# A graph network's attention scores, copied to all partitions by transfers instead of TensorE products

## The chip, the cores and the metric

The kernel runs on one core of one Trainium2 chip. The metric is the device time of one execution in microseconds, given as the median of the runs. Engines are named as the profile names them: PE is TensorE (its matmuls), PEld its weight loads, DVE is VectorE, ACT is ScalarE, POOL is GpSimd and SP is SyncE, which only issues transfers here. A "q" behind a name means the engine's own instruction queue.

## What is computed

The reference is a stack of graph networks and feed-forward blocks over 625 nodes with 768 features and 20000 edges. Two of its blocks, a GAT and a relational GAT with three relations, have two layers each, and each layer needs for every edge the score `leaky_relu(a_src[source] + a_dst[target])`, a softmax over the edges of each target, and a weighted sum of the sources' rows:

```python
h = (x @ W.T).reshape(n, heads, out_ch)
a_src = jnp.einsum('nhc,hc->nh', h, att_src)
a_dst = jnp.einsum('nhc,hc->nh', h, att_dst)
e = jax.nn.leaky_relu(a_src[src] + a_dst[dst], 0.2)
...
out = jax.ops.segment_sum(alpha[:, :, None] * h[src], dst, num_segments=n)
```

## The kernel before

The kernel works densely: the edges have been counted earlier into a matrix targets x sources, whose logarithms (`log_counts`) lie in memory, and each attention layer computes all 640 x 640 scores. The 625 nodes are padded to `NP = 640`, that is `T = 5` tiles of 128 partitions. Targets lie on partitions, sources along the free dimension. So the targets' scores are one number per partition, but the sources' scores are needed as a row of 640 numbers that is the same on all 128 partitions. That row, for each head (and relation), is `broad[:, j]`.

A layer is made of three such blocks in a row:

1. `Projection.run` (L507 on): TensorE multiplies the nodes with the weights; VectorE copies `values` (L605) and then `scores` (L611), which has 128 partitions x 5 tiles x (2 x heads) columns: the sources' scores first, then the targets'.
2. `spread` (L1496 to L1534), the function that is changed. TensorE transposes `scores` tile by tile into PSUM (L1512), ScalarE copies the result to `turned` (L1527, L1528), one row of 640 source scores on one partition for each column of `scores`. Then for each of the n rows TensorE multiplies `turned` with `pick[:, j]`, a matrix that is one on partition j and zero elsewhere (L1520), so that row j of `turned` comes out on all 128 partitions, in two halves of 320 columns. The products alternate between two pairs of PSUM banks, and ScalarE copies each pair to `broad[:, j]` (L1532). The matrices `pick` are made by VectorE at the block's start (L1507). SyncE and GpSimd have nothing in this block.
3. `attend` (L920 to L1121): SyncE loads `log_t`, a tile of 128 x 640 numbers for each relation and tile of targets (L952). GpSimd adds the target's score to `broad` (L966), VectorE applies the leaky relu (L989) and adds `log_t` (L993), ScalarE takes the exponential (L1052), TensorE transposes it (L1089) and multiplies it with the values (L1103).

`spread` is called four times in this order: with n = 8 rows (GAT, layer 1, eight heads), n = 1 (GAT, layer 2), n = 12 (relational GAT, layer 1: three relations with four heads) and n = 3 (its layer 2), 24 rows in all. `broad` is written in `spread` alone and read in `attend` alone, and `scores` has 2n columns, so before the change 2n rows are transposed.

The top of the program allocates tensors in the device's memory (L2495 on), some of which serve to pass numbers from one layout to another. One case that the prediction uses is `top_two` (L1765), where a tile `gatesT` of 32 x 640 is stored to memory after two copies on ScalarE (L1807, L1808), SyncE waits for its landing (L1821, L1822) and the block ends. The loads that repeat one row of memory for all partitions, written `partition_broadcast(P)`, are biases and norm parameters of 768 numbers: `row` (L1547), `affine` (L263, L264), `attn_row` (L469).

Of the kernel before, what the change touches and what calls it, by code (L numbers as in the profile page):

```python
# [6 lines left out]
ACT = mybir.ActivationFunctionType  # L7
F32 = mybir.dt.float32
# [6 lines left out]
P = 128  # L15
NODES = 625
T = (NODES + P - 1) // P
NP = T * P
# [5 lines left out]
HALF = NP // 2  # L24
# [76 lines left out]
def scratch(nc, m, ctx):  # L101

    m.stage += 1
    stage = m.stage
    return lambda name, shape, dt: ctx.enter_context(nc.sbuf_tensor(f"{name}_{stage}", shape, dt))
# [1389 lines left out]

def spread(nc, m, rows, n, broad):  # L1496

    total = rows.shape[2]
    t_ready, t_saved, o_ready, o_saved, ready = (m.c[k] for k in ("turned", "turned_saved", "mixed", "mixed_saved", "rows_ready"))
    with ExitStack() as ctx:  # L1500
        sb = scratch(nc, m, ctx)
        pick = sb("pick", [total, n, P], F32)
        turned = sb("turned_s", [total, NP], F32)
        with nc.Block() as block:  # L1504
            @block.vector
            def _(dve):
                nc.vector.tensor_copy(pick[:], m.ident[0:total, 0:n].unsqueeze(2).to_broadcast([total, n, P])).then_inc(ready.sem, 1)  # L1507

            @block.tensor
            def _(pe):  # L1510
                for t in range(T):
                    ins = nc.tensor.transpose(m.psum[0:total, t // 4, (t % 4) * P:(t % 4 + 1) * P], rows[:, t], m.ident[:])  # L1512
                ins.then_inc(t_ready.sem, 1)
                pe.wait_ge(ready.sem, ready.at(1))
                pe.wait_ge(t_saved.sem, t_saved.at(1))
                for j in range(n):
                    if j >= 2:
                        pe.wait_ge(o_saved.sem, o_saved.at(j - 1))
                    for c in range(2):
                        ins = nc.tensor.matmul(m.psum[:, 4 + 2 * (j % 2) + c, 0:HALF], pick[:, j], turned[:, c * HALF:(c + 1) * HALF],  # L1520
                                               start=True, stop=True)
                    ins.then_inc(o_ready.sem, 1)

            @block.scalar
            def _(act):
                act.wait_ge(t_ready.sem, t_ready.at(1))
                nc.scalar.activation(turned[:, 0:512], m.psum[0:total, 0, :], ACT.Copy)  # L1527
                nc.scalar.activation(turned[:, 512:NP], m.psum[0:total, 1, 0:P], ACT.Copy).then_inc(t_saved.sem, 1)  # L1528
                for j in range(n):
                    act.wait_ge(o_ready.sem, o_ready.at(j + 1))  # L1530
                    b = 4 + 2 * (j % 2)
                    nc.scalar.activation(broad[:, j].rearrange("p (c n) -> p c n", c=2), m.psum[:, b:b + 2, 0:HALF],  # L1532
                                         ACT.Copy).then_inc(o_saved.sem, 1)
        ready.close(1), t_ready.close(1), t_saved.close(1), o_ready.close(n), o_saved.close(n)  # L1534

def finish_rows(nc, m, rows, bias, turned=None, relu=False, onto=None, ahead=None):
# [39 lines left out]
def gat_block(nc, m, g):  # L1577
# [8 lines left out]
    with ExitStack() as ctx:  # L1586
        sb = scratch(nc, m, ctx)
        columns = sb("columns", [P, 8, NP], F32)
        out = sb("out", [P, T, 1024], F32)
        with ExitStack() as inner:  # L1590
            sb1 = scratch(nc, m, inner)
            values = sb1("values", [P, T, 1024], F32)
            scores = sb1("scores", [P, T, 16], F32)
            with ExitStack() as product:
                projection = scored(1, scratch(nc, m, product), values, scores)
                normalise(nc, m, m.X, m.H, m.eps5, turned=m.HT, ahead=projection)

                projection.run(m.HT, LogCounts(nc, m, scratch(nc, m, product), [0, 1, 2]))
            broad = sb1("broad", [P, 8, NP], F32)
            spread(nc, m, scores, 8, broad)  # L1600
            attend(nc, m, 1, 8, 128, [values], out, broad=broad, near=scores[:, :, 8:16], logs=(3,))
        values = sb("values", [P, T, D], F32)
        scores = sb("scores", [P, T, 2], F32)
        broad = sb("broad", [P, 1, NP], F32)
        with ExitStack() as product:
            projection = scored(2, scratch(nc, m, product), values, scores)
            finish_rows(nc, m, out, g["L1_gnn_b1"], turned=columns, relu=True, ahead=projection)
            projection.run(columns)
        spread(nc, m, scores, 1, broad)
        attend(nc, m, 1, 1, D, [values], m.H, broad=broad, near=scores[:, :, 1:2], logs=(3,))  # L1610
        finish_rows(nc, m, m.H, g["L1_gnn_b2"], onto=m.X)
# [128 lines left out]
def rgat_block(nc, m, g):  # L1740

    R = 3
    for layer, heads in ((1, 4), (2, 1)):
        W = g[f"L2_gnn_W{layer}"]
        with ExitStack() as ctx:
            sb = scratch(nc, m, ctx)
            values = [sb(f"values{r}", [P, T, D], F32) for r in range(R)]
            scores = sb("scores", [P, T, 2 * R * heads], F32)
            with ExitStack() as product:
                sb2 = scratch(nc, m, product)  # L1750
                jobs = [Job(W[r], values[r], merged=m.merged[f"L2_{layer}"][:, r], order="p (n h) -> p n h", sizes={"n": 2},
                            scores=lambda t, r=r: scores[:, t].rearrange("p (n r h) -> p n r h", n=2, r=R)[:, :, r]) for r in range(R)]
                projection = Projection(nc, m, sb2, jobs)
                if layer == 1:
                    normalise(nc, m, m.X, m.H, m.eps5, turned=m.HT, ahead=projection)
                else:
                    elu_rows(nc, m, m.H, bias=g["L2_gnn_b1"], turned=m.HT, ahead=projection)
                projection.run(m.HT)
            broad = sb("broad", [P, R * heads, NP], F32)
            spread(nc, m, scores, R * heads, broad)  # L1760
            attend(nc, m, R, heads, D // heads, values, m.H, broad=broad, near=scores[:, :, R * heads:], logs=(0, 1, 2))
    finish_rows(nc, m, m.H, g["L2_gnn_b2"], onto=m.X)
# [339 lines left out]
def tiles_bound(experts):  # L2102

    return (PAIRS_OF - experts) // P + experts
# [388 lines left out]
def gnn_ffn_kernel(nc, g, out):  # L2493
    m = Memory()
    m.stage = 0  # L2495
    with ExitStack() as ctx:
        m.c = {name: Counter(ctx.enter_context(nc.semaphore(name))) for name in COUNTERS}
        m.c |= {name: Counter(ctx.enter_context(nc.semaphore(name)), 0) for name in POOL_DMA_COUNTERS}
        m.psum = ctx.enter_context(nc.psum_tensor("psum", [P, 8, 512], F32))
        one = lambda name, shape, dt: ctx.enter_context(nc.sbuf_tensor(name, shape, dt))  # L2500
        m.grid = nc.dram_tensor("grid", (NP * NP, 8), F32).ap()
        m.grid1 = [nc.dram_tensor(f"grid1_{k}", (NP * NP, 1), F32).ap() for k in range(2)]
        m.logs = nc.dram_tensor("log_counts", (4, NP, NP), F32).ap()
        m.counts = nc.dram_tensor("counts", (4, NP, NP), F32).ap()
        m.from_dram = {h: nc.dram_tensor(f"from_rows_{h}", (NP, D + h), F32).ap() for h in (8, 1)}
        m.to_dram = {h: nc.dram_tensor(f"to_rows_{h}", (NP, D + h), F32).ap() for h in (8, 1)}
        m.gates32 = nc.dram_tensor("gates_32", (32, NP), F32).ap()
        m.tokens = nc.dram_tensor("tokens", ((tiles_bound(8) + 1) * P, D), F32).ap()
        m.made = nc.dram_tensor("made", (tiles_bound(8) * P, D), F32).ap()
        m.combined = nc.dram_tensor("combined", (32, 65, D), F32).ap()  # L2510
        setup(nc, m, g, one)
        for block in (gat_v2_block, switch_block, gat_block, quant_block, rgat_block, deep_experts_block, gcn_block):
            block(nc, m, g)
        gated_experts_block(nc, m, g, out)
# [43 lines left out]
```

## Time and profile before

| | |
|---|---|
| median of 3 runs | 4104.39 us (4098.01 to 4109.56) |
| the profiled execution | 4102.31 us, span 4100.6 us |
| mean granted clock of TensorE | 0.873 |
| TensorE busy | 3037.6 us, 74% of the span |
| VectorE, ScalarE, GpSimd busy | 1797.9, 1242.1 and 1252.2 us |

The span is the time from the first to the last instruction of the profiled execution; its own time is 1.7 us longer. Busy times are sums over the whole program. The granted clock is a fraction of TensorE's full speed of 2.4 GHz; 0.50 is its lower level of 1.2 GHz.

### The profile page before, as it was taken

The numbers are of one execution on the slowest core, as the hardware profiler recorded it, in microseconds if no ns is written. First come the engines' busy times: TensorE is split into PE (matmuls) and PEld (weight loads), VectorE is DVE, ScalarE is ACT, GpSimd is POOL, SyncE is SP. The second block draws the span as 40 slices with busy tenths as digits, with TensorE's granted clock in tenths as the row PEclk, the third lists the DMA queues.
The fourth block names the chain that finished last, engine by engine and source line by source line (L and its number), as shares of the span: only waits on it lengthen the run. The fifth ranks groups of instructions, "written<-read, shape, count | busy, mean of one in ns | idle before, by whom it ended". The sixth has DMA issues, their size and how long they took to land. (4 is left out here: it accounts for less than half of the span.)

```text
span 4100.6 us, 41977 instructions
## 1 busy us (share of the span) xinstructions
PE 3037.6 (74%) x12498; PEld 1852.7 (45%) x12498; DVE 1797.9 (44%) x3629; ACT 1242.1 (30%) x1985; POOL 1252.2 (31%) x1118
## 2 busy tenths in 40 slices
PE   4777677756889734553687749789777889889995
PEld 2333233345444433123456425675455545546663
DVE  4588888857366654426357251561321011211111
ACT  0477677734278600111034010550211100000000
POOL 0477677710277777710024000420100000010001
PEclk9999999968989956876789869799888999889998
DMA  7666766642487779954421010111103200135622
GB/s 287 200 189 187 217 193 190 188 155 99 141 251 214 219 241 319 334 189 120 148 74 43 20 64 23 39 45 39 48 5 108 75 33 37 45 137 210 224 99 76
DMA packets 171238, 566.67 MB, mean 138 GB/s; under 512 B 44898, under 2 KB 54498, under 8 KB 167396
## 3 DMA queue, kind: packets, MB, share of 16 engines
q0 software_dynamic: 65840, 275.56, 22.5%
q1 hardware_dynamic: 105268, 289.41, 20.3%
q8 instruction: 77, 1.26, 0.1%
q14 instruction: 53, 0.43, 0.0%
HBM read 566.31 MB, written 69.34 MB: 155 GB/s over the span
## 5 line engine op out<-in xcount | busy, mean ns | idle before, releaser
L822 PE MATMUL psum<-from_hot,to_hot 128*128 128x512 bf16 x2400 | 620.6, 390 | 256.8 <-DVE from_hot L731 189.7
L546 PE MATMUL psum<-weights,HT 128*128 128x384 f32 (+7 forms) x1800 | 569.0, 478 | 29.7 <-DVEq L570 14.5
L690 POOL DMA_INDIRECT source_rows<-from_rows,from_row x320 | 354.2, 1107 | 482.4 <-POOLq L507 385.5
L725 DVE TENSOR_TENSOR summed<-source_rows,target_rows 128x776 f32<-128x776 f32 (+1 forms) x320 | 308.6, 965 | 387.3 <-DMA target_rows<-to_rows,to_row 384.4
L799 ACT ACTIVATE to_hot<-distance,ones 128x640 bf16<-128x640 f16 x480 | 397.4, 828 | 250.9 <-PE psum L825 240.6
L546 PEld LDWEIGHTS psum<-weights,HT 128*128 128x128 f32 x1800 | 338.0, 202 | 259.1 <-issue 72.0
L822 PEld LDWEIGHTS psum<-from_hot,to_hot 128*128 128x128 bf16 x2400 | 215.9, 100 | 527.2 <-issue 169.6
L796 ACT ACTIVATE distance<-iota,minus_to 128x640 f16<-128x640 f16 x480 | 390.0, 813 | 184.8 <-PEq L507 184.8
L966 POOL TENSOR_SCALAR sum_t<-broad,scores 128x640 f32<-128x640 f32 x95 | 181.7, 1919 | 739.4 <-POOLq L1504 638.8
L699 POOL DMA_INDIRECT grid<-score,cell x320 | 350.5, 1095 | 164.0 <-issue 87.5
L690 POOL DMA_INDIRECT target_rows<-to_rows,to_row x320 | 319.4, 998 | 99.1 <-issue 96.7
L1103 PE MATMUL psum<-values,turned_t 128*128 128x192 f32 (+2 forms) x1400 | 290.7, 364 | 19.1 <-PE psum L1089 13.8
L1103 PEld LDWEIGHTS psum<-values,turned_t 128*128 128x128 f32 x1400 | 222.3, 192 | 85.7 <-issue 27.3
L1089 PE MATMUL psum<-ident,probs 128*128 128x128 f32 x825 | 131.4, 302 | 112.9 <-ACT probs L1052 101.7
L2301 POOL DMA_INDIRECT tokens<-H,send x10 | 9.8, 982 | 666.1 <-POOLq L2126 663.4
L412 PE MATMUL psum<-vectors_L,weights_turned 128*128 128x2 f32 (+2 forms) x768 | 123.3, 296 | 109.5 <-DMA weights_turned<-in_L_gnn_W_turned 94.6
L863 PE MATMUL psum<-HT,counts 128*65 128x384 f32 x256 | 121.5, 636 | 101.2 <-DMA HT<-in_L_ffn_Wl 101.2
L824 PE MATMUL psum<-to_hot,from_hot 128*128 128x512 bf16 x480 | 187.2, 390 | 0.0
L731 DVE TENSOR_SCALAR from_hot<-iota,counted 128x640 bf16<-128x640 f16 x480 | 165.6, 382 | 33.8 <-PE psum L825 32.9
L412 PEld LDWEIGHTS psum<-vectors_L,weights_turned 128*128 128x128 f32 x768 | 122.0, 253 | 113.5 <-DMA weights_turned<-in_L_gnn_W_turned 95.1
L1052 ACT ACTIVATE probs<-score_t,top 128x640 f32<-128x640 f32 x165 | 135.8, 827 | 109.9 <-DVE top L1004 109.8
L320 PE MATMUL psum<-ident,H 128*128 128x128 f32 x270 | 51.3, 364 | 158.6 <-DVE H L282 116.9
(363 smaller groups left out, 4059.4 us busy)
## 6 DMA issues: line engine op xcount, KB each, us to landing
gate<-in_L_ffn_w_gate SPq DMA_DIRECT2D x18, 2304.0 KB, 8.7
up<-in_L_ffn_w_up SPq DMA_DIRECT2D x18, 2304.0 KB, 13.7
down<-in_L_ffn_w_down SPq DMA_DIRECT2D x18, 2304.0 KB, 18.8
HT<-in_L_ffn_Wl SPq DMA_DIRECT2D x32, 768.0 KB, 8.5
weights<-in_L_gnn_W SPq DMA_DIRECT2D x8, 2304.0 KB
log_t<-log_counts SPq DMA_DIRECT2D x50, 320.0 KB, 3.3
weights_turned<-in_L_gnn_W_turned SPq DMA_DIRECT2D x36, 384.0 KB, 4.3
grid<-zeros SPq DMA_DIRECT2D x5, 2560.0 KB, 22.0
```

Source lines behind the costliest of these rows:

```text
L412: ins = self.nc.tensor.matmul(self.m.psum[:, self.BANK, first:first + v.n], self.view(v)[:, c, k * P:(k + 1) * P], self.coef[v.key][:, c], ...
L546: ins = nc.tensor.matmul(m.psum[:, 3 * (u % 2) + c, 0:hi - lo], columns[:, k, t * P:(t + 1) * P], weights[:, j % 2, k, lo:hi], start=(k == ...
L690: nc.gpsimd.indirect_dma_start(out=to[:, j], out_offset=None, in_=table, in_offset=bass.IndirectOffsetOnAxis(ap=row[:, n:n + 1], axis=0)). ...
L699: nc.gpsimd.indirect_dma_start(out=grids[k], out_offset=bass.IndirectOffsetOnAxis(ap=m.cell[:, n:n + 1], axis=0), in_=score[:, n % U], in_ ...
L725: added = steps.mark(nc.vector.tensor_tensor(z, source_rows[:, j], target_rows[:, j], ALU.add))
L731: nc.vector.tensor_scalar(from_hot[:, (H * j + c) % HOTS], m.iota16[:], m.counted[:, passes[n_pass], bass.ds(tile, 1)], None, ALU.is_equal ...
L796: nc.scalar.activation(distance[:, j % 2], m.iota16[:], ACT.Abs, bias=m.minus_to[:, bass.ds(tile, 1)]).then_inc(far.sem, 1)
L799: nc.scalar.activation(to_hot[:, j % HOTS], distance[:, j % 2], ACT.Relu, bias=m.ones[:, 0:1], scale=-1.0).then_inc(to_ready.sem, 1)
L822: nc.tensor.matmul(wide(t), to_hot[:, slot, t * P:(t + 1) * P], from_hot[:, slot, 0:512], start=first, stop=last)
L824: nc.tensor.matmul(m.psum[:, T, :], columns, to_hot[:, slot, 0:512], start=first, stop=last)
L966: ins = nc.gpsimd.tensor_scalar(total[:, u % 2, r], broad[:, r * Hn + h], near[:, t, r * Hn + h:r * Hn + h + 1], None, ALU.add)
L1103: ins = nc.tensor.matmul(m.psum[:, 4 + 2 * (u % 2) + c, 0:w], turned[:, u % 2, r, k * P:(k + 1) * P], values[r][:, k, h * width + c * w:h ...
```

## The change

`spread` no longer multiplies. Only the n rows that are needed are transposed and copied to `turned`. SyncE then stores `turned` to a small table in memory, waits until it has landed, and issues n loads, each of which reads one row of 2560 bytes for all 128 partitions of `broad[:, j]`. It waits for all of them, and the block ends. `pick`, the products and their evictions are gone. The block before and the block behind are as they were.

```diff
-                    ins = nc.tensor.transpose(m.psum[0:total, t // 4, (t % 4) * P:(t % 4 + 1) * P], rows[:, t], m.ident[:])
+                    ins = nc.tensor.transpose(m.psum[0:n, t // 4, (t % 4) * P:(t % 4 + 1) * P], rows[:, t, 0:n], m.ident[:])
                 ins.then_inc(t_ready.sem, 1)
-                pe.wait_ge(ready.sem, ready.at(1))
-                pe.wait_ge(t_saved.sem, t_saved.at(1))
-                for j in range(n):
-                    if j >= 2:
-                        pe.wait_ge(o_saved.sem, o_saved.at(j - 1))
-                    for c in range(2):
-                        ins = nc.tensor.matmul(m.psum[:, 4 + 2 * (j % 2) + c, 0:HALF], pick[:, j], turned[:, c * HALF:(c + 1) * HALF],
-                                               start=True, stop=True)
-                    ins.then_inc(o_ready.sem, 1)
...
             def _(act):
                 act.wait_ge(t_ready.sem, t_ready.at(1))
-                nc.scalar.activation(turned[:, 0:512], m.psum[0:total, 0, :], ACT.Copy)
-                nc.scalar.activation(turned[:, 512:NP], m.psum[0:total, 1, 0:P], ACT.Copy).then_inc(t_saved.sem, 1)
+                nc.scalar.activation(turned[:, 0:512], m.psum[0:n, 0, :], ACT.Copy)
+                nc.scalar.activation(turned[:, 512:NP], m.psum[0:n, 1, 0:P], ACT.Copy).then_inc(t_saved.sem, 1)
+
+            @block.sync
+            def _(sp):
+                sp.wait_ge(t_saved.sem, t_saved.at(1))
+                sp.dma_start(m.spread_rows[0:n], turned[:]).then_inc(spread_out.sem, 16)
+                sp.wait_ge(spread_out.sem, spread_out.at(16))
                 for j in range(n):
-                    act.wait_ge(o_ready.sem, o_ready.at(j + 1))
-                    b = 4 + 2 * (j % 2)
-                    nc.scalar.activation(broad[:, j].rearrange("p (c n) -> p c n", c=2), m.psum[:, b:b + 2, 0:HALF],
-                                         ACT.Copy).then_inc(o_saved.sem, 1)
+                    sp.dma_start(broad[:, j], m.spread_rows[j].partition_broadcast(P)).then_inc(spread_in.sem, 16)
+                sp.wait_ge(spread_in.sem, spread_in.at(16 * n))
...
+        m.spread_rows = nc.dram_tensor("spread_rows", (12, NP), F32).ap()
```

## Rows read from the trace of the kernel before

**Rows 1.** The page: busy time by engine, and the chain that ended last.
```profile
PE 3037.6 (74%) x12498; PEld 1852.7 (45%) x12498; DVE 1797.9 (44%) x3629; ACT 1242.1 (30%) x1985; POOL 1252.2 (31%) x1118
...
POOL 0%; DMA 0%; issue 0%; DVE 0%; POOLq 0%; PEldq 0%
```

**Rows 2.** Timeline, first call (n = 8): start, duration, engine, line, instruction, [idle before <- releaser].
```profile
2094.95 0.68 DVE L1507 COPY pick<-ident 16x1024 f32<-16x1024 f32 x1 [0.32 <-PEq L507]
...
2096.19 0.25 ACT L1528 ACTIVATE turned_s<-psum 16x128 f32<-16x128 f32 x1
...
2096.59 17.40 PE L1520 MATMUL psum<-turned_s,pick 16*128 16x320 f32 x32 [0.93 <-ACT turned_s L1528]
...
2114.02 0.70 ACT L1532 ACTIVATE broad<-psum 128x640 f32<-128x640 f32 x1 [1.43 <-PE psum L1520]
2114.99 0.81 SPq L952 DMA_DIRECT2D log_t<-log_counts  x2
...
2117.85 0.83 DVE L989 SCALAR_TENSOR_TENSOR sum_t<-sum_t 128x640 f32<-128x640 f32 x1 [22.22 <-DMA log_t<-log_counts]
```

**Rows 3.** Windows, four calls: length, busy by engine, clock, DMA share, GB/s.
```profile
2096.44:2114.99 18.55, 17.40 (x32) 10.47 (x32) 0.00 (x0) 5.62 (x8) 0.00 (x0) 0.50 0.00 0
2296.68:2299.87 3.19, 2.04 (x4) 0.86 (x4) 0.00 (x0) 0.70 (x2) 0.00 (x0) 0.59 0.00 0
2556.87:2583.95 27.08, 25.93 (x48) 15.56 (x48) 0.00 (x0) 8.45 (x13) 0.00 (x0) 0.50 0.00 0
2897.67:2905.36 7.69, 6.54 (x12) 3.58 (x12) 0.00 (x0) 2.11 (x3) 0.00 (x0) 0.52 0.00 0
```

**Rows 4.** Windows of PE in the first call: length, busy, clock, DMA share, GB/s.
```profile
2094.00:2096.00 2.00, 0.70 (x5) 0.97 0.00 0
2096.00:2098.00 2.00, 1.42 (x3) 0.50 0.00 0
```

**Rows 5.** Line L1527 in all four calls: durations in ns (min/median/max), shapes.
```profile
L1527 ACT ACTIVATE turned_s<-psum x4: 586/586/587, 2095.7 to 2896.9; 16x512 f32<-16x512 f32 x1, 2x512 f32<-2x512 f32 x1, 24x512 f32<-24x512 f32 x1, 6x512 f32<-6x512 f32 x1
```

**Rows 6.** Timeline of the store in `top_two` and the next block's start.
```profile
3088.41 0.25 ACT L1808 ACTIVATE gatesT<-psum 32x128 f32<-32x128 f32 x1
3088.69 0.34 SPq L1821 DMA_DIRECT2D gates<-gatesT  x1
3090.93 0.27 DVE L1965 MEMSET w<- 128x256 f32 x1 [4.41 <-PEq L1779]
```

**Rows 7.** Timeline behind the second call (n = 1).
```profile
2299.87 0.80 SPq L952 DMA_DIRECT2D log_t<-log_counts  x2
...
2302.77 0.83 DVE L989 SCALAR_TENSOR_TENSOR sum_t<-sum_t 128x640 f32<-128x640 f32 x1 [7.36 <-DMA log_t<-log_counts]
```

**Rows 8.** DMA view, 2349 to 2354 us: one repeated-row load alone.
```profile
q1 hardware_dynamic: 144, 0.39, 20.2%
...
row<-in_L_gnn_b SPq DMA_DIRECT2D x1, 384.0 KB, 3.4
```

**Rows 9.** DMA view, 1871.4 to 1877.4 us: two repeated-row loads alone.
```profile
q1 hardware_dynamic: 288, 0.79, 36.8%
...
affine<-in_L_gnn_lno_w SPq DMA_DIRECT2D x1, 384.0 KB, 3.5
```

**Rows 10.** Windows: six `log_t` loads, and 987 to 989 us; columns of rows 3.
```profile
2584.90:2591.20 6.30, 0.00 (x0) 0.00 (x0) 1.92 (x3) 1.91 (x2) 6.30 (x4) 0.50 0.90 305
987.00:989.00 2.00, 0.00 (x0) 0.00 (x0) 2.00 (x6) 0.38 (x1) 0.00 (x0) 0.50 0.92 183
```

**Rows 11.** DMA view, issued from 986 to 989 us.
```profile
weights<-in_L_gnn_Wos SPq DMA_DIRECT2D x1, 2304.0 KB
...
affine<-in_L_gnn_ln_w SPq DMA_DIRECT2D x1, 384.0 KB, 3.9
...
attn_row<-in_L_gnn_attno SPq DMA_DIRECT2D x1, 384.0 KB, 5.7
```

**Rows 12.** Windows of PE in two `attend` calls; columns of rows 4.
```profile
2126.00:2127.00 1.00, 1.00 (x9) 0.70 0.00 0
...
2314.00:2315.00 1.00, 1.00 (x4) 0.83 0.00 0
```

More of the change, by code:

```diff
@@ L1496, in spread @@
 def spread(nc, m, rows, n, broad):
-    total = rows.shape[2]
-    t_ready, t_saved, o_ready, o_saved, ready = (m.c[k] for k in ("turned", "turned_saved", "mixed", "mixed_saved", "rows_ready"))
+    t_ready, t_saved, spread_out, spread_in = (m.c[k] for k in ("turned", "turned_saved", "stored", "rows_loaded"))
     with ExitStack() as ctx:
         sb = scratch(nc, m, ctx)
-        pick = sb("pick", [total, n, P], F32)
-        turned = sb("turned_s", [total, NP], F32)
+        turned = sb("turned_s", [n, NP], F32)
         with nc.Block() as block:
-            @block.vector
-            def _(dve):
-                nc.vector.tensor_copy(pick[:], m.ident[0:total, 0:n].unsqueeze(2).to_broadcast([total, n, P])).then_inc(ready.sem, 1)
             @block.tensor
@@ L1526, in _ @@
                 act.wait_ge(t_ready.sem, t_ready.at(1))
-                nc.scalar.activation(turned[:, 0:512], m.psum[0:total, 0, :], ACT.Copy)
-                nc.scalar.activation(turned[:, 512:NP], m.psum[0:total, 1, 0:P], ACT.Copy).then_inc(t_saved.sem, 1)
-                for j in range(n):
-                    act.wait_ge(o_ready.sem, o_ready.at(j + 1))
-                    b = 4 + 2 * (j % 2)
-                    nc.scalar.activation(broad[:, j].rearrange("p (c n) -> p c n", c=2), m.psum[:, b:b + 2, 0:HALF],
-                                         ACT.Copy).then_inc(o_saved.sem, 1)
-        ready.close(1), t_ready.close(1), t_saved.close(1), o_ready.close(n), o_saved.close(n)
+                nc.scalar.activation(turned[:, 0:512], m.psum[0:n, 0, :], ACT.Copy)
[5 more added lines that the diff above has]
+                sp.wait_ge(spread_out.sem, spread_out.at(16))
+                for j in range(n):
+                    sp.dma_start(broad[:, j], m.spread_rows[j].partition_broadcast(P)).then_inc(spread_in.sem, 16)
+                sp.wait_ge(spread_in.sem, spread_in.at(16 * n))
+        t_ready.close(1), t_saved.close(1), spread_out.close(16), spread_in.close(16 * n)
 def finish_rows(nc, m, rows, bias, turned=None, relu=False, onto=None, ahead=None):
```

## The prediction

> **What bounds the kernel now.** I read the page first. TensorE is the busiest engine with 74% of the span [rows 1], but that is an average over eight blocks of the network, and the change touches only four short places, so the share decides nothing. The page's chain of work that ended last stops after a few microseconds at the end of the program and is of no use here. I went instead to the timeline around each call of `spread`, and there the order of work is plain [rows 2]: the projection's last copy on VectorE, a block boundary, five transposes, two copies to `turned`, then the products and their evictions, then the next block boundary, behind which SyncE issues `log_t` and GpSimd makes its first sum. Nothing runs beside it. In the four stretches from the end of the second copy (its start plus 0.25 us) to SyncE's first instruction of the next block, VectorE and GpSimd are at zero, no byte moves, and TensorE fills 51.9 of 56.51 us [rows 3]. So whatever replaces the products is on the path that sets the end, microsecond for microsecond, and so is whatever they leave behind. The four stretches are 18.55 us for 8 rows, 3.19 for 1, 27.08 for 12 and 7.69 for 3.
>
> What makes a row dear is the clock. The granted clock is 0.97 while the transposes run, 0.50 from 2096 us on, and 0.50 as a mean over the products of the long calls [rows 3, 4]; that is the lower level, 1.2 GHz. TensorE had waited at the block boundary and for ScalarE's copies just before. In steady state ScalarE waits 1.43 us for TensorE and copies for 0.70 us [rows 2], so a row costs 2.13 us: (18.55 - 0.27 - 1.24)/8 = 2.13, where 0.27 us is from the last copy's end (2114.02 + 0.70) to SyncE's issue at 2114.99, and 1.24 us is the start and drain of the chain. TensorE is the limit of this chain, ScalarE is not.
>
> **What is removed.** 96 matmul records of 320 columns (24 rows, two halves, two records each), 24 evictions of 0.70 us and four copies of the identity into `pick`. The last are worth nothing: in the first place `pick` is done at 2094.95 + 0.68 us, before ScalarE's second copy is at 2096.19 + 0.25 [rows 2]; the longest is 1536 columns against 1024 there, 0.3 us more, and still ends first. The transposes write fewer rows, but their moving side keeps 128 columns, and ScalarE's copy takes 586 ns whether 24 or 2 partitions are written [rows 5]; I cost that edit at nothing. In all, 56.51 us go.
>
> **What is added.** In each call one store of n x 2.5 KB, a wait for its landing, n loads of 320 KB, and a wait for all. SyncE had nothing to do in this block, and GpSimd's queue has nothing in flight, so the waits hold up nobody who was not already held by the block's end. But everybody is held by that.
>
> The store: the same construction stands elsewhere in the kernel. A [32, 640] tile goes to memory after two copies on ScalarE, SyncE waits for it, and the block ends: the copies end at 3088.41 + 0.25 = 3088.66 us, and the next block's first instruction starts at 3090.93 [rows 6]. That is 2.27 us with one block exit in it. Taking off the exit (0.27 us) leaves 2.0 us from `turned` saved to the wait passed. The new tables are 2.5 to 30 KB instead of 80 KB; I keep 2.0, with 1.8 and 2.5 as ends.
>
> The first load: `log_t`, of the same 320 KB and the same shape on the SBUF side, reaches its consumer 2117.85 - 2114.99 = 2.86 us after issue [rows 2], and 2302.77 - 2299.87 = 2.90 us in the second place [rows 7]. Those read 128 different rows of memory. A load that repeats one row for all partitions exists too: the 384 KB bias lands after 3.4 us [rows 8]. A load of 320 KB should lie between, and I take 3.1 us, with ends of 2.9 and 3.4.
>
> Each further load, c: here the trace shows no run of eight or twelve repeated-row loads, so I bound it. Lower end: the single bias load keeps 16 engines busy for 20.2% of a 5 us window, 1.01 us for 384 KB [rows 8], that is 0.84 us for 320 KB. Two such loads issued back to back, alone in the queue, keep them busy for 36.8% of 6 us, 1.10 us each, so 0.92 us scaled [rows 9]. Six plain loads in a row go at 305 GB/s from 2584.9 to 2591.2 us, which is 327.7 KB / 305 GB/s = 1.07 us each [rows 10]. Upper end: at 987 to 989 us, with two repeated-row loads, a third and 2304 KB loads of weights in the queue [rows 11], only 183 GB/s move at a DMA share of 0.92 [rows 10], which is 1.79 us for a load. I take c = 1.0 us, since a long queue is nearest to the six plain loads, and the bias row shows that repeating the source row does not by itself slow the packets. SyncE issues a load in some 0.4 us (0.81 us for two) [rows 2], less than c, so it hides behind the transfer before.
>
> By the Trainium skill ("DMA: Bandwidth & Descriptors", Anatomy of one DMA) a DMA costs about 2.0 us fixed, mostly the receipt of the write, plus its bytes at 436 GB/s. By that a queue of n loads would end after 2.0 + 0.75 n us; with the store and the exit the four calls would take an estimated 35.3 us, and the saving would be 21 us instead of the one below. The trace agrees on the store (2.0 us), and its queue of six 320 KB loads is slower than that rate (1.07 against 0.75 us each).
>
> The sum for a call: 2.0 (store) + 0.05 (SyncE passes and issues) + 3.1 (first load) + (n - 1) c + 0.27 (exit) = 5.4 + (n - 1) us. For 8, 1, 12 and 3 rows: 12.4, 5.4, 16.4 and 7.4 us, together 41.6 us. Against 56.51 us that is **-14.9 us**: -6.1, +2.2, -10.7 and -0.3. The one-row call gets worse and the three-row call breaks even; the twelve-row call carries the change. With the cheap ends (1.8, 2.9, 0.84) the total is 4 x 5.02 + 20 x 0.84 = 36.9, or -19.6 us; with c at 1.79 it is 21.6 + 35.8 = 57.4, or +0.9 us.
>
> **What comes after.** `attend` starts at the same boundary with the same loads. TensorE starts it at the low clock already, and gets the high one only after some work: between 2126 and 2127 us in the first place, 11.4 us after SyncE's issue, and between 2314 and 2315 in the second, 14.5 us after it [rows 2, 7, 12]. After the change TensorE sits idle where it ran at 0.50, so it starts `attend` at 0.50 again: no cost. The moment of the rise already differs by about 3 us between two places, and a later rise by 3 us costs some 1.5 us. Over four places I allow 5 us either way.
>
> The profiled execution took 4102.31 us (span 4100.6), 2.1 us below the median of the three runs. So the changed kernel's should be 4087.4 in a run like that one, and 4104.4 - 14.9 = **4089.5 us** as a median.
>
> **Rivals.** (a) *Loads at burst rate*: a long queue of repeated rows goes as fast as the single bias load, c = 0.84 with the cheap ends: -19.6 us, 4085. For it: the busy times of the bias and of the pair [rows 8, 9]. Against it: six plain loads took 1.07 us each [rows 10]. The estimate above from the Trainium skill ("DMA: Bandwidth & Descriptors") points this way.
> (b) *Repeated reads crawl*: sixteen engines reading one row of memory, several times over, go as at 987 us; c = 1.79 and the gain is gone: +0.9 us, 4105. For it: the one stretch with three repeated-row loads queued [rows 10, 11]. Against it: the weights stood in the same queue there, and the pair alone shows no such slowness [rows 9].
> (c) *Gain given back by the clock*: TensorE's rise comes later in two or three `attend` calls: -14.9 + 5 = -10 us, 4094. For it: the two places differ already. Against it: it can as well come earlier.
> (d) *Slower*: the loads do not overlap, each waits out its own 2.9 us before the next moves. Then the calls take 24 x 2.9 + 4 x 2.32 = 78.9 us, +22 us, 4127. More generally the kernel is slower by over 12.3 us once c passes (56.51 + 12.3 - 21.6)/20 = 2.36 us, and breaks even at 1.75. Against it: six plain loads are through 6.3 us after the first byte, not 17 [rows 10]. The Trainium skill ("DMA: Bandwidth & Descriptors", Rules for kernel authors) warns against many small transfers and wants 1 MiB or more in each; the same page's fixed part, if it were paid in full for every load, would give an estimated 24 x 2.75 us for the loads. By the six loads of `log_t` the trace does not agree.
>
> **How the numbers follow.** Chances: forecast 0.52, (a) 0.15, (b) 0.20, (c) 0.10, (d) 0.03. A measurement of this kernel tells about 0.3% from no change, here 12.3 us. The forecast's 14.9 us lies close above that, so of its chance about 0.42 counts as faster and 0.10 as within; (a) is faster, (b) and (c) are within, (d) is slower. That gives faster 0.57, same 0.40, slower 0.03. The range reaches from (a) less 3 us for the spread of the runs (4081) to (b) (4105); it leaves out the upper half of (b), all of (d) and a little of (a), less than 2 in 10.
>
> **What would show it.** Right: from `turned` saved to `log_t` issued, stretches near 12.4, 5.4, 16.4 and 7.4 us; about 2.0 us from the store's issue to the first load's; DMA share near 0.9 and some 320 GB/s during the loads; TensorE idle there, with the clock at 0.50 when `attend` begins, and `attend` of the same length as before. Wrong: loads that land more than 1.4 us apart (then b), a store that takes over 3 us to be passed, or a clock that rises much later or earlier in `attend`, which would be seen as a longer or shorter stretch between the same two block boundaries.

## The result, and the profile after

The changed kernel takes 4091.98 us (median of 20 runs, 4078.56 to 4105.27), the kernel before 4106.39 us (median of 20 runs, 4097.39 to 4119.17). The ratio is 0.9964, 95% interval 0.9953 to 0.9975: 0.36% faster, some 14.8 us. The forecast was 4089.5 us and a gain of 14.9 us. A second timing of the same two kernels (e10 below) gave 0.9946, some 22 us.

Runs of one kernel lie up to 27 us apart, so single spans say little. Time inside the changed places says more. I use two lengths for each of the four calls: from `turned` saved (the start of ScalarE's second copy plus 0.25 us) to SyncE's first instruction of the next block, as in [rows 3], and from there on to the end of `attend`, which is where SyncE issues the next bias. First the windows of the changed kernel; the columns are those of [rows 3].

```profile
2094.19:2106.12 11.93, 0.00 (x0) 0.00 (x0) 0.00 (x0) 0.00 (x0) 0.00 (x0) 0.50 0.65 221
2289.84:2294.76 4.92, 0.00 (x0) 0.00 (x0) 0.00 (x0) 0.00 (x0) 0.00 (x0) 0.67 0.23 67
2552.03:2566.82 14.79, 0.00 (x0) 0.00 (x0) 0.00 (x0) 0.00 (x0) 0.00 (x0) 0.58 0.71 268
2880.38:2887.50 7.12, 0.00 (x0) 0.00 (x0) 0.00 (x0) 0.00 (x1) 0.00 (x0) 0.62 0.44 139
```

No compute engine works in them; the transfer engines do. 18.55, 3.19, 27.08 and 7.69 us have become 11.93, 4.92, 14.79 and 7.12, together 38.76 instead of 56.51: -17.75 us. The profiled spans differ by 19.1 us; the other 1.35 us are the balance of stretches that the change doesn't touch (-2.25 us before the first call alone, +2.03 us between the first and the second).

The timeline of the first call, which answers to [rows 2], shows how the 11.93 us are made:

```profile
2093.94 0.25 ACT L1513 ACTIVATE turned_s<-psum 8x128 f32<-8x128 f32 x1
2094.21 0.29 SPq L1518 DMA_DIRECT2D spread_rows<-turned_s  x1
2095.76 3.77 SPq L1521 DMA_DIRECT2D broad<-spread_rows  x8
2106.12 0.80 SPq L952 DMA_DIRECT2D log_t<-log_counts  x2
...
2106.26 3.77 POOL L966 TENSOR_SCALAR sum_t<-broad,scores 128x640 f32<-128x640 f32 x2 [96.05 <-POOLq L1502]
2109.09 0.83 DVE L989 SCALAR_TENSOR_TENSOR sum_t<-sum_t 128x640 f32<-128x640 f32 x1 [16.72 <-DMA log_t<-log_counts]
```

The store is passed after 1.55 us. The eight loads are issued in 3.77 us and the block ends 10.36 us after the first issue. The other calls, in the same view:

```profile
2289.86 0.24 SPq L1518 DMA_DIRECT2D spread_rows<-turned_s  x1
2291.03 0.33 SPq L1521 DMA_DIRECT2D broad<-spread_rows  x1
2294.76 0.80 SPq L952 DMA_DIRECT2D log_t<-log_counts  x2
...
2552.05 0.32 SPq L1518 DMA_DIRECT2D spread_rows<-turned_s  x1
2553.66 5.71 SPq L1521 DMA_DIRECT2D broad<-spread_rows  x12
2566.82 2.80 SPq L952 DMA_DIRECT2D log_t<-log_counts  x6
...
2880.41 0.27 SPq L1518 DMA_DIRECT2D spread_rows<-turned_s  x1
2881.78 1.30 SPq L1521 DMA_DIRECT2D broad<-spread_rows  x3
2887.50 2.69 SPq L952 DMA_DIRECT2D log_t<-log_counts  x6
```

From the first load's issue to the block's end it is 3.73 us for 1 row, 5.72 for 3, 10.36 for 8 and 13.16 for 12. So one load costs 3.46 us (3.73 less the exit of 0.27, which is carried over from the kernel before), and each further one (13.16 - 3.73)/11 = 0.86 us in the longest call, 0.95 in the call of 8 and 1.00 in the call of 3. It looks as if short queues were dearer, but the second profile of the same kernel (e10) turns the order round. Its windows from the first load's issue to the block's end, for 8, 1, 12 and 3 rows:

```profile
2093.63:2103.67 10.04, 0.00 (x0) 0.00 (x0) 0.00 (x0) 0.00 (x0) 0.00 (x0) 0.50 0.72 261
2288.59:2292.38 3.79, 0.00 (x0) 0.00 (x0) 0.00 (x0) 0.00 (x0) 0.00 (x0) 0.60 0.35 86
2549.52:2563.75 14.23, 0.00 (x0) 0.00 (x0) 0.00 (x0) 0.00 (x0) 0.00 (x0) 0.50 0.80 276
2879.34:2884.84 5.50, 0.00 (x0) 0.00 (x0) 0.00 (x0) 0.00 (x0) 0.00 (x0) 0.55 0.59 179
```

There a further load costs 0.95 us in the call of 12, 0.89 in the call of 8 and 0.86 in the call of 3. So c is 0.9 us, by 0.90 and 0.92 as means over the twenty further loads, and no effect of the queue's length is shown. In the changed kernel's windows the transfers start slowly and then run at a steady rate (columns of [rows 3], the long call first, then the first call in two parts); at 361 GB/s a load of 327.7 KB takes 0.91 us.

```profile
2555.00:2565.50 10.50, 0.00 (x0) 0.00 (x0) 0.00 (x0) 0.00 (x0) 0.00 (x0) 0.50 0.96 361
2096.50:2098.50 2.00, 0.00 (x0) 0.00 (x0) 0.00 (x0) 0.00 (x0) 0.00 (x0) 0.50 0.71 157
2098.50:2105.00 6.50, 0.00 (x0) 0.00 (x0) 0.00 (x0) 0.00 (x0) 0.00 (x0) 0.50 0.96 354
```

`attend` itself is as long as it was: 110.57, 48.87, 173.41 and 131.86 us against 110.40, 49.20, 172.75 and 132.59 before, 0.23 us less in all. TensorE enters it at the low clock, as it did. The high one comes about 14 us after SyncE's issue in both of the places of [rows 12]; it was 11.4 and 14.5 us:

```profile
2119.00:2120.00 1.00, 0.85 (x4) 0.50 0.00 0
2120.00:2121.00 1.00, 1.00 (x7) 0.57 0.00 0
...
2307.00:2308.00 1.00, 1.00 (x2) 0.50 0.00 0
2308.00:2309.00 1.00, 1.00 (x4) 0.71 0.00 0
```

### The profile page after: what moved, and what is told of

Read it like the earlier page. It is cut to its first block and busy times, and to the rows that moved or that the text cites. A ratio compares the mean times of both kernels' runs of the same rounds, so it can differ in the third digit from the quotient of the medians.

```text
span 4081.5 us, 41703 instructions
## 1 busy us (share of the span) xinstructions
PE 2984.7 (73%) x12320; PEld 1822.3 (45%) x12402; DVE 1796.0 (44%) x3625; ACT 1225.7 (30%) x1961; POOL 1263.1 (31%) x1118
## 5 line engine op out<-in xcount | busy, mean ns | idle before, releaser
L546 PE MATMUL psum<-weights,HT 128*128 128x384 f32 (+7 forms) x1800 | 566.6, 476 | 29.8 <-DVEq L570 14.5
L1103 PE MATMUL psum<-values,turned_t 128*128 128x192 f32 (+2 forms) x1400 | 290.4, 364 | 19.1 <-PE psum L1089 12.7
L1089 PEld LDWEIGHTS psum<-ident,probs 128*128 128x128 f32 x825 | 103.5, 155 | 170.8 <-ACT probs L1052 154.1
```

The costliest lines, as they stand in the source:

```text
L546: ins = nc.tensor.matmul(m.psum[:, 3 * (u % 2) + c, 0:hi - lo], columns[:, k, t * P:(t + 1) * P], weights[:, j % 2, k, lo:hi], start=(k == ...
L1089: ins = nc.tensor.transpose(m.psum[:, b, (c % 4) * P:(c % 4 + 1) * P], probs[:, u % 2, r, c * P:(c + 1) * P], m.ident[:])
L1103: ins = nc.tensor.matmul(m.psum[:, 4 + 2 * (u % 2) + c, 0:w], turned[:, u % 2, r, k * P:(k + 1) * P], values[r][:, k, h * width + c * w:h ...
```

## The experiments

All times in this table are from one profiled execution of each kernel: the sums over the four calls, from `turned` saved to `log_t` issued, and from `turned` saved to the end of `attend`. The ratio is to the kernel before, with its 95% interval, where the kernel was timed.

| kernel | calls of 8, 1, 12, 3 rows | sum | to the end of attend | ratio |
|---|---|---|---|---|
| before | 18.55, 3.19, 27.08, 7.69 | 56.51 | 521.45 | 1 |
| changed | 11.93, 4.92, 14.79, 7.12 | 38.76 | 503.47 | 0.9964 (0.9953 to 0.9975) |
| e1_double | 18.74, 6.67, 24.99, 9.98 | 60.38 | 524.42 | |
| e2_one_load | 10.72, 5.02, 13.46, 6.28 | 35.48 | 499.27 | 0.9938 (0.9917 to 0.9959) |
| e3_distinct | 12.25, 4.66, 14.87, 6.41 | 38.19 | 503.29 | |
| e4_warm_products | 16.95, 3.21, 23.85, 5.48 | 49.49 | 515.04 | 0.9995 (0.9977 to 1.0014) |
| e5_wide_products | 10.48, 2.95, 14.79, 5.10 | 33.32 | 498.39 | 0.9953 (0.9930 to 0.9977) |
| e6_late_wait | 2.35, 1.95, 3.38, 3.11 | (loads moved) | 487.55 | 0.9926 (0.9900 to 0.9953) |
| e7_wide_with_pauses | 12.93, 2.46, 14.30, 4.61 | 34.30 | 497.80 | |
| e8_mixed | 2.33, 2.46, 3.36, 4.61 | (loads moved) | 483.72 | 0.9905 (0.9883 to 0.9928) |
| e9_wide_timed | 13.00, 2.47, 14.30, 4.62 | 34.39 | 497.84 | 0.9950 (0.9933 to 0.9967) |
| e10_changed_again | 11.61, 4.98, 15.87, 6.91 | 39.37 | 504.74 | 0.9946 (0.9929 to 0.9964) |

**e1_double: what a further load costs.**

```diff
+                for j in range(n):
+                    sp.dma_start(twice[:, j], m.spread_rows[j].partition_broadcast(P)).then_inc(spread_in.sem, 16)
                 for j in range(n):
                     sp.dma_start(broad[:, j], m.spread_rows[j].partition_broadcast(P)).then_inc(spread_in.sem, 16)
-                sp.wait_ge(spread_in.sem, spread_in.at(16 * n))
+                sp.wait_ge(spread_in.sem, spread_in.at(32 * n))
...
```

> Every row is loaded twice, first into a spare tile, so a call has 2n loads behind its store. Theory 1 (each further load costs what the transfer engines need for its bytes, c = 0.86 us as read from the changed kernel's calls of 1 and 12 rows): the 24 extra loads lengthen the four stretches by 24 x 0.86 = 20.6 us, 6.9 us in the call of 8 and 10.3 us in the call of 12. Rival (a long queue of loads that repeat one row slows down, as at 987 us of the kernel before): c rises towards 1.79 us, over 30 us in all, and the longest call shows it most. Rival (SyncE's issue sets the pace): 24 x 0.47 = 11 us.

The four stretches grow by 21.6 us, 0.90 us for each of the 24 extra loads: 6.81 us in the call of 8 and 10.20 in the call of 12, 0.85 us each. Twenty-four loads in one queue are no slower, load for load, than twelve. The call of 3 grew by 2.86 us for three loads. The call of 1 grew by 1.75 us for a single one, twice the usual price, and that stays unexplained. The windows of the two long calls have 281 and 316 GB/s as a mean against 221 and 268, since the store and the slow start are spread over more loads:

```profile
2112.80:2131.54 18.74, 0.00 (x0) 0.00 (x0) 0.00 (x0) 0.00 (x1) 0.00 (x0) 0.50 0.80 281
2576.27:2601.26 24.99, 0.00 (x0) 0.00 (x0) 0.00 (x0) 0.00 (x0) 0.00 (x0) 0.55 0.87 316
```

The rival (b), crawling repeated reads, falls, and so does the pace of SyncE's issues (0.47 us for each load) as the limit.

**e3_distinct: does repeating a row in memory cost anything?** `broad` is filled from 128 different rows of `log_counts`, so its numbers are others than the scores; the store stays.

```diff
-                    sp.dma_start(broad[:, j], m.spread_rows[j].partition_broadcast(P)).then_inc(spread_in.sem, 16)
+                    sp.dma_start(broad[:, j], m.logs[j % 4][(j // 4) * P:(j // 4 + 1) * P]).then_inc(spread_in.sem, 16)
```

> The n loads read 128 different rows of 2560 bytes of the table of logarithms instead of one row repeated; the store and its wait stay, and broad holds other numbers. If repeating one row in memory costs something (as the upper bound of the prediction has it), the stretches shorten by up to 0.1 us for each load. If repeating helps, c rises from 0.86 towards the 1.07 us of the six log_t loads of the kernel before: +2 us in the call of 12. If neither, the stretches stay within 0.5 us.

The calls of 8 and 12 differ by +0.32 and +0.08 us, the calls of 1 and 3 by -0.26 and -0.71. For long queues no difference is seen, as far as one profile tells: e10 moved the call of 12 by 1.1 us with no edit at all. A short one may pay 0.3 to 0.7 us for the repetition, since e10 moved the calls of 1 and 3 by 0.06 and 0.21 us only; one profile does not show it, and it stays open.

**e2_one_load: one load of n rows in place of n loads.**

```diff
-                for j in range(n):
-                    sp.dma_start(broad[:, j], m.spread_rows[j].partition_broadcast(P)).then_inc(spread_in.sem, 16)
-                sp.wait_ge(spread_in.sem, spread_in.at(16 * n))
+                sp.dma_start(broad[:, 0:n], m.spread_rows[0:n].partition_broadcast(P)).then_inc(spread_in.sem, 16)
+                sp.wait_ge(spread_in.sem, spread_in.at(16))
...
```

> The n loads become one load of n x 2560 bytes for each partition. The bytes are the same. Theory 1 (bytes decide): the four stretches from turned saved to log_t issued stay within 1.5 us of the changed kernel's (11.9, 4.9, 14.8, 7.1 us), since SyncE's issues were hidden already. Rival (each load carries a fixed part that does not hide): the call of 12 gets shorter by 2 us or more.

The calls get shorter by 1.21, -0.10, 1.33 and 0.84 us, 3.28 in all. That is within the 1.5 us that the first theory allowed for each call and below the rival's 2 us, but it appears in all three calls with more than one row. Against e10, which is the changed kernel again, these calls are shorter by 0.89, 2.41 and 0.63 us, and there the call of 12 passes the rival's mark. So the gain is most likely real, 0.17 to 0.20 us for each of the twenty further loads; which of the two theories' sizes it has in the long call is not settled. By the Trainium skill ("DMA: Bandwidth & Descriptors", Rules for kernel authors) the highest bandwidth wants 1 MiB or more in a transfer; the trace agrees, with 3.3 us less for 24 loads made into four. The timed ratio of 0.9938 is 0.26% below the changed kernel's 0.9964, more than the 3.3 us explain (0.08%), but only 0.08% below the 0.9946 of e10; the intervals overlap, and the calls are the better witness.

**e4, e5, e7 and e9: why a row cost 2.13 us on TensorE.** The prediction put the low clock down to the pauses in which TensorE waits for VectorE and ScalarE. e4 fills these pauses with spare matmuls, in the old kernel:

```diff
                     pe.sem_inc(used.sem, 1)
+                if extra and bias is None:
+                    for _ in range(2):
+                        nc.tensor.matmul(m.psum[:, 7, :], m.ident[:], m.X[:, 0, 0:512], start=True, stop=True)
...
                 ins.then_inc(t_ready.sem, 1)
+                for _ in range(2):
+                    nc.tensor.matmul(m.psum[:, 2, :], m.ident[:], m.X[:, 0, 0:512], start=True, stop=True)
```

> The kernel before, with two spare matmuls of 512 columns behind the projection of the two blocks and two more between the transposes and the products, so that TensorE is not idle while VectorE and ScalarE copy. Theory 1 (a row cost 2.13 us because the granted clock had fallen to 0.50 in these pauses): the clock stays at 1.0, a row costs about 1.1 us, the four stretches fall from 56.5 to about 33 us, and the old way with a fast clock beats the transfers (38.8 us). Rival (the clock falls for another reason, or the records' time is not set by the clock): rows stay at 2.1 us and the kernel is some 3 us longer than before by the spare work.

Neither theory holds as it stands. The windows (columns of [rows 4]) and ScalarE's timeline in the call of 8 rows:

```profile
2112.00:2114.00 2.00, 2.00 (x8) 1.00 0.00 0
2114.00:2128.00 14.00, 13.14 (x26) 0.52 0.00 0
```

```profile
2114.50 0.70 ACT L1537 ACTIVATE broad<-psum 128x640 f32<-128x640 f32 x1 [0.37 <-PE psum L1525]
2116.51 0.70 ACT L1537 ACTIVATE broad<-psum 128x640 f32<-128x640 f32 x1 [1.30 <-PE psum L1525]
2118.64 0.70 ACT L1537 ACTIVATE broad<-psum 128x640 f32<-128x640 f32 x1 [1.43 <-PE psum L1525]
```

The clock is 1.00 at the start, ScalarE waits 0.37 us, and a row costs 1.07 us: half the clock was indeed the price. But then the clock falls to 0.50 all the same, and rows cost 2.13 us again. TensorE has no pause there, in the call of 8 (first three windows) as in the call of 12:

```profile
2113.00:2114.00 1.00, 1.00 (x5) 1.00 0.00 0
2114.00:2115.00 1.00, 1.00 (x4) 0.73 0.00 0
2115.00:2116.00 1.00, 1.00 (x3) 0.50 0.00 0
2578.00:2579.00 1.00, 1.00 (x5) 0.84 0.00 0
2579.00:2580.00 1.00, 1.00 (x3) 0.50 0.00 0
```

The spare matmuls also hold the products up, which start 0.87 us after `turned` is saved and not 0.15 as before, so the call of 1 gains nothing. The products use 16 partitions of 128 (24 in the call of 12). e5 keeps the spare matmuls and fills `turned` with zeros and `pick` with zero rows up to 128 partitions:

```diff
-        pick = sb("pick", [total, n, P], F32)
-        turned = sb("turned_s", [total, NP], F32)
+        pick = sb("pick", [P, n, P], F32)
+        turned = sb("turned_s", [P, NP], F32)
...
+                nc.vector.memset(turned[:], 0.0).then_inc(wiped.sem, 1)
-                nc.vector.tensor_copy(pick[:], m.ident[0:total, 0:n].unsqueeze(2).to_broadcast([total, n, P])).then_inc(ready.sem, 1)
+                nc.vector.tensor_copy(pick[:], m.ident[:, 0:n].unsqueeze(2).to_broadcast([P, n, P])).then_inc(ready.sem, 1)
...
```

> As e4_warm_products, and the products take all 128 partitions: turned is filled up with zeros and pick has 128 rows, so that the same numbers come out. In e4 the clock fell to 0.50 about 2 us into the products although TensorE was never idle for long, and the two calls with 16 and 24 rows stayed slow. Theory 2 (the products on few partitions let the clock fall, the pauses only made it fall earlier): the granted clock stays at 1.0, a row costs 1.1 us in all calls, and the four stretches sum to about 33 us, less than the transfers' 38.8. Rival (the products' short records or their pace let it fall, or the fall has its own time): rows go back to 2.13 us after about two, as in e4.

The clock stays at 1.00 through all four calls, rows cost 1.08 us, and the stretches sum to 33.32 us, as expected. The edit fills both operands at once, so it does not show which of the two matters. Windows of the calls of 8 and 12:

```profile
2091.00:2096.00 5.00, 5.00 (x19) 1.00 0.00 0
2096.00:2101.00 5.00, 4.64 (x18) 1.00 0.00 0
2546.00:2559.00 13.00, 12.90 (x48) 1.00 0.00 0
```

e7 takes the spare matmuls away again and leaves the filled tiles.

> As e5_wide_products, without the spare matmuls: the pauses at the block's start are back. If the pauses alone make the clock fall, the granted clock is 0.50 when the products start, and products on 128 partitions bring it back after some of them, so that the call of 12 begins at 2.13 us per row and ends at 1.1 us. If only the narrow products make it fall, it stays at 1.0 from the start, and the stretches sum to about 33 us.

Windows of PE, three in the call of 8 and one in the call of 12:

```profile
2101.00:2107.00 6.00, 5.63 (x11) 0.50 0.00 0
2107.00:2109.00 2.00, 2.00 (x9) 0.92 0.00 0
2109.00:2113.00 4.00, 4.00 (x16) 1.00 0.00 0
2558.00:2569.00 11.00, 10.86 (x41) 1.00 0.00 0
```

Each cause shows in one place. In the call of 8 the clock falls in the pause and comes back under the wide products; in the call of 12 it never falls. So a pause can bring the clock down, as it did in the first of these two calls, but only the narrow products kept it there. Why it fell in one call and not in the other is not shown: the pauses ahead of the transposes and of the products were 1.68 and 0.99 us in the one and 1.40 and 0.99 us in the other. The four stretches sum to 34.30 us, 22.2 us less than before, for one fill of a tile in each call and no transfer at all. e9 is the same kernel, timed:

> The same kernel as e7_wide_with_pauses, timed. If one looked at execution tells truly that filling the old products up to 128 partitions gives 23.7 us from turned saved to the end of attend (521.5 against 497.8 us), the ratio to the kernel before is 0.994, and it lies at or slightly below the changed kernel's. If that execution was a lucky one, the ratio is 0.997 or more.

Its stretches repeat within 0.1 us (34.39). Its ratio of 0.9950 (0.9933 to 0.9967) lies between the 0.994 and the 0.997 of the two cases, nearer to the first, and it stands beside 0.9946 (0.9929 to 0.9964) of the changed kernel, timed along with it:

> The changed kernel as it is, for comparison on the same chip in the same call. By every account so far its stretches from turned saved to log_t issued are 11.9, 4.9, 14.8 and 7.1 us within 0.5 us each, and its ratio to the kernel before is 0.9964 within 0.001.

This expectation held for three calls; the call of 12 took 15.87 us, 1.1 us more than before, and the ratio was 0.0018 lower than the first measurement, past the 0.001 that I gave it. So a stretch of one profiled execution is good to about 1 us in the long call, and differences smaller than that carry little. The intervals of the two measurements overlap. What the transfers win over the old products, wide products win too: by the calls they are ahead by 4 to 7 us, by the timing they can't be told apart.

**e6_late_wait and e8_mixed: a better version.** In the changed kernel the loads are on the path only because the block's end waits for all. e6 moves them into `attend` and gives each row its own counter (`h` is the head, `r` the relation, `t` the tile of targets); ScalarE gets the same wait for the rows that it reads:

```diff
+                def fill(h):
+                    for r in range(R):
+                        j = r * Hn + h
+                        sp.dma_start(broad[:, j], m.spread_rows[j].partition_broadcast(P)).then_inc(m.c[f"wide_{j}"].sem, 16)
+                if not G:
+                    fill(0)
                 for t in range(T):
+                    if t == 1 and not G:
+                        for h in range(1, Hn):
+                            fill(h)
...
                             for r in range(pool_part):
+                                if t == 0:
+                                    c = m.c[f"wide_{r * Hn + h}"]
+                                    pool.wait_ge(c.sem, c.at(16))
...
```

> The changed kernel with its loads moved into attend: spread ends when the table has landed, attend's SyncE issues the rows of the first head, then the first log_t, then the other rows, and GpSimd and ScalarE wait for each row when they first use it. Theory 1 (in the changed kernel the loads stand on the path only because the block's end waits for all of them; GpSimd's sum of 1.88 us per row is slower than a load of 0.86 us): against the changed kernel VectorE's first use comes 7.8, 1.2, 10.5 and 3.4 us earlier after the store, 23 us in all, and the kernel is about 37 us (0.9%) faster than the one before. Rival (loads beside attend's own traffic and its first heads come too late, and GpSimd stalls on them): less than 12 us of these 23 arrive.

15.9 of the 23 us arrive (503.47 to 487.55): 6.5, -0.3, 7.8 and 1.9 us. That is short of the theory and clear of the rival. The timelines of SyncE and GpSimd in the call of 12 show where the rest stayed:

```profile
2558.39 1.30 SPq L950 DMA_DIRECT2D broad<-spread_rows  x3
2559.73 1.95 SPq L963 DMA_DIRECT2D log_t<-log_counts  x3
2561.72 4.82 SPq L950 DMA_DIRECT2D broad<-spread_rows  x9
...
2562.74 1.88 POOL L980 TENSOR_SCALAR sum_t<-broad,scores 128x640 f32<-128x640 f32 x1 [251.02 <-DMA broad<-spread_rows]
2564.86 1.88 POOL L980 TENSOR_SCALAR sum_t<-broad,scores 128x640 f32<-128x640 f32 x1 [0.23 <-DMA broad<-spread_rows]
2569.02 8.33 POOL L980 TENSOR_SCALAR sum_t<-broad,scores 128x640 f32<-128x640 f32 x3 [2.28 <-DMA broad<-spread_rows]
```

GpSimd begins its first sum 4.35 us after the first issue (2558.39) instead of 3.46, and the second head's first sum waits another 2.28 us for its row, whose load was issued behind three `log_t` loads. The call of 1 has nothing to overlap and gains nothing. So e8 takes each call the way that was cheapest: late loads for 8 and 12 rows, wide products for 1 and 3.

```diff
+    if n <= 3:
+        return spread_products(nc, m, rows, n, broad)
...
```

> The cheaper way for each call: the calls of 8 and 12 rows store the table and load late as in e6_late_wait, the calls of 1 and 3 rows use products on 128 partitions as in e7_wide_with_pauses. From turned saved to the end of attend those calls took 116.0, 180.4, 51.0 and 136.2 us there, 483.6 us together, against 503.5 us in the changed kernel and 521.5 us in the one before. Theory: the parts do not touch each other, so the four places sum to 483 to 486 us, and the kernel takes about 36 us (0.9%) less than the one before. Rival: the late loads' gain in e6 came from that execution's clock in attend; then the calls of 8 and 12 come out some 5 us longer than there.

The four places sum to 483.72 us, on the number that was worked out. The ratio is 0.9905 (0.9883 to 0.9928), the lowest of all kernels here, against 0.9946 (0.9929 to 0.9964) of the changed kernel, timed along with it. From e6's 0.9926 (0.9900 to 0.9953) the timing can't tell it; the places can, by 3.8 us.

## Why the prediction was right, point by point

1. *Everything in the block is on the path.* Right. The calls lost 17.75 us, the profiled span 19.1, the medians 14.4.
2. *What is removed.* Right: 56.51 us went, and the transposes did not get cheaper (0.71 us for five against 0.70).
3. *The store, 2.0 + 0.05 us.* Too dear. From `turned` saved to the first load issued it is 1.57, 1.19, 1.63 and 1.40 us for 20, 2.5, 30 and 7.5 KB. The neighbour of 80 KB from which I took 2.0 [rows 6] is larger, and the four stores do rise with their size; that the size is the whole reason was not tried. -2.4 us over four calls.
4. *The first load, 3.1 us.* Too cheap: it is 3.46 us in the one-row call, 3.52 in e10, past the upper end of 3.4. Part of that is the way of counting, as the DMA view of this call has it landed after 3.3 us, between the 3.0 and 3.1 of the pairs of `log_t` in the kernel before and the 3.4 of the bias [rows 8]:

```profile
broad<-spread_rows SPq DMA_DIRECT2D x1, 320.0 KB, 3.3
```

   The bounds for `log_t` (2.86 and 2.90 us) were read up to VectorE's start and without a block's end behind them. +1.4 us over four calls.
5. *Each further load, c = 1.0 us.* Too dear: it is 0.90 us as a mean over twenty further loads, 0.92 in e10. -2.0 us. The 1.07 us of the six plain loads [rows 10] was the wrong neighbour, and not because their rows differ: e3's twelve plain loads take 14.87 us like the repeated ones. Its 305 GB/s is a mean over a slow start and a dip in the middle, as windows of the kernel before show (columns of [rows 3]):

```profile
2584.90:2586.00 1.10, 0.00 (x0) 0.00 (x0) 0.00 (x0) 1.08 (x2) 1.10 (x2) 0.50 0.83 195
2587.00:2588.00 1.00, 0.00 (x0) 0.00 (x0) 0.00 (x0) 0.00 (x0) 1.00 (x2) 0.50 1.09 353
2588.00:2589.00 1.00, 0.00 (x0) 0.00 (x0) 0.00 (x0) 0.00 (x0) 1.00 (x1) 0.50 0.69 197
2589.00:2590.00 1.00, 0.00 (x0) 0.00 (x0) 0.72 (x1) 0.00 (x0) 1.00 (x2) 0.50 0.94 369
```

6. *The sum.* 38.76 us against 41.6, so the calls lost 17.75 us and not 14.9. The three errors, two too dear and one too cheap, make -2.9 us; the rounding of 5.42 to 5.4 in the forecast is the rest. The calls went -6.6, +1.7, -12.3 and -0.6 us against -6.1, +2.2, -10.7 and -0.3. The one-row call got worse and the three-row call nearly broke even, as said. That the first timing's 14.8 us stands so close to the forecast's 14.9 is therefore luck: its interval reaches from 10 to 19 us, and the second timing gave 22 us.
7. *Nothing behind the block.* Right: `attend` keeps its length within 0.23 us in all. In the first place the clock rises about 3 us later and in the second a little earlier, inside the 5 us allowed, and it is not seen in the lengths.
8. *Why a row was dear.* Half right. The low clock doubles the row's price: e4's first rows cost 1.07 us. That the pauses brought it down, as the prediction suggests, is only part of it: e4 has no pause and the clock falls under the narrow products; e5 and e7 hold it with wide ones. The step did not enter the sum, but it is the one with consequences, since it hides an alternative as good as the change.

Of the rivals, burst rate (a) came nearer in c (0.84 for a measured 0.90) than the forecast, but not in the first load. The crawl (b) is refuted by e1 and e3; what made the stretch at 987 us slow was not tried. (c) did not show in the lengths of `attend`. The serial queue (d) is refuted by the profile after: twelve loads in 12.9 us. The estimate from the Trainium skill ("DMA: Bandwidth & Descriptors", Anatomy of one DMA) was 35.3 us for the four calls; the trace has 38.76, with 3.46 us for one load against that estimate's 2.75 and 0.90 for a further one against 0.75. That section's figures are for transfers issued from GpSimd, and these were issued from SyncE.

The chance of 0.57 for faster by more than 0.3% was not too low: the measured 0.36% lies just above that line and its interval (0.25 to 0.47%) on both sides of it, and the second timing has 0.54% (0.36 to 0.71%).

## What to carry to other kernels

A row that is to stand on all partitions costs about 0.9 us by a queue of repeated-row loads once 5 us for the store and the first load are paid. Against products at half clock (2.13 us a row) that loses with one row and wins a little with three; against products at full clock (1.08 us a row) it loses with one and with three, and with 8 and 12 the two lie within 1.6 us of each other. Before moving work off TensorE, look at the granted clock of its stretch: here products on 16 or 24 partitions ran at half clock, and the same products filled up to 128 partitions cost half as much as soon as the clock was up. And where a block's end waits for a queue of loads whose first user takes them one by one, a counter for each load and the wait at the user is worth more than faster loads: 16 us here, against 3 for merging them.

## What the runs showed of the hardware that was not expected

- TensorE at 1.00 fell to 0.50 while it was continuously busy with products on 16 and 24 partitions (e4), and stayed at 1.00 through as many products on 128 (e5). Zeros in the added partitions were enough.
- A long queue of loads that repeat one 2560-byte row reached 361 GB/s over 10.5 us, as fast as 128 different rows (14.79 against 14.87 us in the call of 12). The first 2 us of the call of 8 went at 157 GB/s.
- Untouched parts move more than the change does. The first call's `turned` was saved between 2091.16 us (e5) and 2116.64 us (e8), though none of these kernels differs by more than a few matmuls up to there.
